# Mixture-of-experts stages with GELU: from every token through all eight experts, to tiles of tokens dispatched to two experts each

**Profiler page.** How to read it: one execution, slowest core, us unless ns; L and a number is a source line. 1 busy time by engine, 2 the same in 40 slices (tenths; PEclk the granted TensorE clock), 3 DMA queues, 4 the chain that set the end, 5 groups by cost and what they waited for, 6 DMA issues and landing times. The chain is left out here.

```text
span 1389.3 us, 26829 instructions
## 1 busy us (share of the span) xinstructions
PE 1105.4 (80%) x9728; PEld 712.6 (51%) x9728; DVE 939.3 (68%) x2104; ACT 775.9 (56%) x1511; POOL 754.5 (54%) x659
## 2 busy tenths in 40 slices
PE   5899998588888888688999969553688888884783
PEld 4677775122222222266788746322566666654562
DVE  7867867777777776478777723456578888885332
ACT  6868864136565666677877714236555665541231
POOL 4876686643332321188667661623378888781322
PEclk9999999559898979899999989775779999875896
DMA  8200000301211110011000012103311111101122
GB/s 238 67 17 1 1 1 0 61 6 26 31 31 31 32 31 0 1 61 61 1 1 1 0 60 67 51 6 119 81 38 39 41 39 40 32 14 67 58 78 65
DMA packets 92154, 55.39 MB, mean 40 GB/s; under 512 B 54253, under 2 KB 85749, under 8 KB 91128
## 3 DMA queue, kind: packets, MB, share of 16 engines
q1 hardware_dynamic: 89975, 49.48, 13.4%
q0 software_dynamic: 2048, 4.20, 1.0%
HBM read 31.06 MB, written 14.20 MB: 33 GB/s over the span
## 5 line engine op out<-in xcount | busy, mean ns | idle before, releaser
L1606 POOL TENSOR_TENSOR arena<-arena 128x512 f32<-128x512 f32 x126 | 214.7, 1724 | 87.0 <-ACT arena L1326 35.8
L1643 POOL TENSOR_TENSOR hr<-arena,hr 128x512 fp32r<-128x512 f32 x128 | 183.2, 1439 | 63.3 <-ACT hr L1226 61.8
L782 PE MATMUL ps<-xp,wup 128*128 128x512 f32 x768 | 196.3, 406 | 15.2 <-POOL wup L1617 8.5
L1326 ACT ACTIVATE arena<-ps 128x512 f32<-128x512 f32 x256 | 142.9, 597 | 108.1 <-PE ps L1029 103.7
L782 PE MATMUL ps<-hr,wdn 128*128 128x512 f32 x768 | 196.1, 404 | 8.2 <-issue 5.5
L1226 ACT ACTIVATE arena<-ps 128x512 f32<-128x512 f32 x256 | 160.0, 625 | 75.7 <-PE ps L782 75.4
L1282 ACT ACTIVATE arena<-ps 128x1024 f32<-128x1024 f32 (+1 forms) x192 | 149.1, 810 | 89.9 <-PE ps L935 88.7
L1892 DVE TENSOR_TENSOR hr<-arena,hr 128x512 fp32r<-128x512 f32 x128 | 132.3, 1048 | 74.3 <-ACT hr L1226 74.1
L782 PEld LDWEIGHTS ps<-xp,wup 128*128 128x128 f32 x768 | 147.2, 195 | 49.4 <-POOL wup L1617 10.7
L2025 DVE TENSOR_TENSOR arena<-arena,ps 128x1024 f32<-128x1024 f32 x189 | 154.2, 857 | 18.1 <-PE ps L1042 17.7
L782 PEld LDWEIGHTS ps<-hr,wdn 128*128 128x128 f32 x768 | 143.7, 189 | 39.0 <-issue 11.2
(11 more groups left out here) (239 smaller groups left out, 1885.0 us busy)
## 6 DMA issues: line engine op xcount, KB each, us to landing
arena<-up_dram SPq DMA_DIRECT2D x16, 256.0 KB, 3.0
arena<-dn_dram SPq DMA_DIRECT2D x16, 256.0 KB, 3.4
ys_rows<-arena SPq DMA_DIRECT2D x8, 320.0 KB, 2.5
arena<-up_dram SPq DMA_DIRECT2D x2, 1024.0 KB, 4.8
arena<-dn_dram SPq DMA_DIRECT2D x2, 1024.0 KB, 6.9
arena<-xs_rows SPq DMA_DIRECT2D x4, 512.0 KB, 4.8
b_parts<-arena SPq DMA_DIRECT2D x1, 1536.0 KB, 5.1
dt_parts<-arena SPq DMA_DIRECT2D x1, 1536.0 KB, 6.4
```

The source lines that it names most:

```text
L782: mm = e.matmul(out, left(a), right(b), start=(first and n == 0), stop=(last and n == 2))
L1326: e.activation(to, ps[:, 4 + n % 2, :].rearrange("p (d m t) -> p t m d", d=DBK, t=TU), ACT.Exp, scale=-1.0).then_inc(SC["decay_ready"], 1)
L1606: e.tensor_tensor(hsf[t % 3][:, cols], decayf[u % 2][:, t4 * W + cols.start:t4 * W + cols.stop], hsf[(t - 1) % 3][:, cols], ALU.mult).then ...
L1643: e.tensor_tensor(hr[:, i % 2, 1, fc, :], hid[:, i % 2, fc, :], hr[:, i % 2, 0, fc, :], ALU.subtract).then_inc(MX["rest_pool"], 1)
```

**Old kernel.**

| what | value |
|---|---|
| time, median of 3 runs | 1359.68 us (1359.09 to 1371.06) |
| span of the profiled execution (its own time, under the profiler) | 1389.3 us |
| TensorE (matmul) busy | 1105.4 us, 80% of the span |
| TensorE weight loads busy | 712.6 us, 51% |
| VectorE busy | 939.3 us, 68% |
| ScalarE busy | 775.9 us, 56% |
| GpSimd busy | 754.5 us, 54% |
| mean granted TensorE clock | 0.860 of full speed |

**Computes.**

```python
x = x + 0.5 * L0_ffn(layernorm(x))     # stage a: GELU mixture   <- changed
x = x + L0_attn(layernorm(x))          # stage b: causal attention, 16 heads of 8
x = x + 0.5 * L0_ffn(layernorm(x))     # stage c: GELU mixture   <- changed
x = x + 0.5 * L1_ffn(layernorm(x))     # stage d: ReLU mixture, one expert per token
x = x + L1_attn(layernorm(x))          # stage e: selective scan
x = x + 0.5 * L1_ffn(layernorm(x))     # stage f: ReLU mixture

def L0_ffn(x):                         # E = 8 experts, hidden width 512
    probs = softmax(x @ router_w + router_b)
    top_w, top_idx = top_k(probs, 2)
    comb = sum(top_w[..., None] * one_hot(top_idx, 8), axis=1)
    out = 0
    for e in range(8):
        h = gelu(x @ expert_up[e].T)                    # 128 -> 512
        out = out + comb[:, e:e+1] * (h @ expert_down[e].T)   # 512 -> 128
    return out
```

**Modification.** Stages a and c use the dispatch of the ReLU stages, with two experts for each token. For each batch of 1024 tokens: the top two experts are picked and slots counted (`gpick`, `gcount`, `gslots`); 16 indirect DMAs scatter each token's row twice; 23 tiles of 128 rows (`NTG = 2*8 + 8 - 1`) are fetched. For each tile TensorE turns it, makes 4 up and 4 down matmuls of 128 columns in plain float32 with the one expert's weights; ScalarE copies the turned rows and does one gelu over 128x512; VectorE copies the expert's up weights (128x512) to a double buffer and the tile's output out of PSUM. The outputs are stored, 16 indirect DMAs gather them, and VectorE adds them to `x` with their weights (`gadd`, 16 operations of 128x128). The splitting of weights and activations, the dense routing weights and the block sums go.

The second batch's addition, norm and projections are placed in the opening of attention; the routing of stage c's first batch in attention's last unit. Stage d runs as two halves, with the second batch's addition, norm, routing and scatter (`between`) after the first batch's tiles.

```diff
+TOP = 2
+NTG = TOP * HT + E - 1
+GLOADS = ((0, 2), (2, 8), (8, 16), (16, NTG))
+GSTORES = ((0, 8), (8, 16), (16, 20), (20, NTG))
+GKEEP = (16, 16)
...
         def gelu_tasks(st, nxt):
...
+                before = [k for b in range(B) for k in rows_of(st, b) + [t(w, b) for w in GROUTED]]
+            else:
+                before = []
+                vector.update({0: [t("stats", 2)], 2: [t("norm", 2), t("stats", 3)], 4: [t("norm", 3)], 7: [t("gpick", 1)],
+                               10: [t("gslots", 1)]})
...
         def relu_tasks(st, nxt):
...
+            if st is relus[0]:
+                before = [t(w, 0) for w in ROUTED]
+                between = [(gelus[1], "gadd", 1)] + rows_of(st, 1) + [t(w, 1) for w in ROUTED]
+                runs = ((0, NTL), (NTL, B * NTL))
...
+        second_tasks = [(gelus[0], "gadd", 1)] + rows_of(stage_of["attention"], 1) + [(stage_of["attention"], "qkv", 1)]
...
         def gelu_mixture_tensor(e, st, nxt):
...
-                    for fc in range(nf):
-                        at_least(e, MX["act_done"], st["act"] + (i - 1) * nf + fc + 1)
-                        products(ps[:, fc, :], lambda a: wup[:, a, k, fc * P:(fc + 1) * P],
-                                 lambda b: xp[:, b, bass.ts(tb, TB)], True, True).then_inc(MX["up_done"], 1)
...
+            for s in range(B * NTG + 2):
+                n = st["ghalf"] * NTG + s
+                if s < B * NTG:
...
+                    at_least(e, GT["xT_ready"], n - 1)
+                    e.transpose(ps[:, 2 + n % 2, 0:P], gxt[b][:, i, :], ident[:]).then_inc(GT["t1_done"], 1)
+                if 1 <= s <= B * NTG:
+                    n1 = n - 1
+                    b1, i1 = divmod(s - 1, NTG)
+                    of[s - 1] = e.value_load(gexpert_of[0:1, b1, i1:i1 + 1], min_val=0, max_val=E - 1)
+                    e.wait_ge(GT["xT_ready"], n1 + 1)
+                    e.wait_ge(GT["weight_copied"], n1 + 1)
+                    at_least(e, GT["act_done"], n1 - 1)
+                    for c in range(nf):
+                        mm = e.matmul(ps[:, n1 % 2, c * P:(c + 1) * P],
+                                      gwup[:, n1 % 2, c * P:(c + 1) * P],
+                                      gxT[:, n1 % 2, :], start=True, stop=True)
+                    mm.then_inc(GT["up_done"], 1)
+                if s >= 2:
+                    n2, ex = n - 2, of[s - 2]
+                    e.wait_ge(GT["act_done"], n2 + 1)
+                    at_least(e, GT["y_copied"], n2 - 1)
+                    for c in range(nf):
+                        mm = e.matmul(ps[:, 4 + n2 % 2, 0:P], ghT[:, n2 % 2, c * P:(c + 1) * P],
+                                      wdn[:, bass.ds(ex, 1), c, :].rearrange("p e d -> p (e d)"), start=(c == 0), stop=(c == nf - 1))
+                    mm.then_inc(GT["y_done"], 1)
...
         def gelu_mixture_scalar(e, st, nxt):
...
+                    e.copy(gxT[:, n % 2, :], ps[:, 2 + n % 2, 0:P]).then_inc(GT["xT_ready"], 1)
...
+                    e.activation(ghT[:, n1 % 2, :], ps[:, n1 % 2, :], ACT.Gelu).then_inc(GT["act_done"], 1)
...
             def gelu_mixture_vector(e, st, nxt):
...
+                        e.tensor_copy(gwup[:, n % 2, :], wup[:, bass.ds(ex, 1), :].rearrange("p e f -> p (e f)")
+                                      ).then_inc(GT["weight_copied"], 1)
...
+                        e.tensor_copy(gxt[b2][:, i2, :], ps[:, 4 + n2 % 2, 0:P]).then_inc(GT["y_copied"], 1)
...
+            def gelu_scatter(m, b):
+                if m == 0:
+                    e.wait_ge(rows_clear[b], CLEAR)
+                e.wait_ge(GT["slots_ready"], B * m + b + 1)
+                for k in range(TOP):
+                    for i in range(HT):
+                        e.indirect_dma_start(scratch[f"xs{b}"], bass.IndirectOffsetOnAxis(ap=gslot_of[:, b, k, i:i + 1], axis=0),
+                                             xn[:, b * HT + i, :], None).then_inc(grows_moved[b], 16)
...
+                elif what == "gadd":
+                    e.wait_ge(grows_moved[g], GMOVE * (2 * m + 2))
+                    for k in range(TOP):
+                        for i in range(HT):
+                            xs = x[:, g * HT + i, :]
+                            e.scalar_tensor_tensor(out=xs, in0=gyg[g][:, k, i, :], scalar=gweight[:, g, k, i:i + 1], in1=xs,
+                                                   op0=ALU.mult, op1=ALU.add).then_inc(GT["added"], 1)
```

More of the change, by code:

```diff
@@ L332, in opening_tasks, with rows_of @@
             return [(st, w, g) for g in blocks for w in tasks_of(st)]
[L334 to L342, removed]
+        def rows_of(st, b):
+            return [(st, w, g) for g in range(b * NTB // B, (b + 1) * NTB // B) for w in tasks_of(st)]
@@ L344, in gelu_tasks @@
+        GROUTED = ["glogits", "gpick", "gcount", "gslots"]
+        ROUTED = ["rlogits", "rpick", "rcount", "rslots"]
         def gelu_tasks(st, nxt):
             t = lambda w, g: (st, w, g)
-            before = [t("stats", 0), t("norm", 0), t("round", 0), t("turn", 0), t("logits", 0), t("round", 1), t("shift", 0),
-                      t("setup", 0), t("route", 0), t("choose", 0), t("split", 0), t("stats", 1)]
-            before = [b for b in before if b not in early_tasks]
             tensor, scalar, vector = {}, {}, {}
-            def place(at, engine, *tasks):
-                engine.setdefault(at, []).extend(tasks)
@@ L356, in gelu_tasks @@
-            early = [(what, g) for _, what, g in early_tasks if st is after[0]] if after else []
+            weights = [t("gweights", b) for b in range(B)]
             if st is gelus[0]:
[L358 to L380, removed]
@@ L405, in relu_tasks @@
             along[B * NTL + 2] = [t("add", n) for n in range(HT)]
             if nxt:
-                along[B * NTL + 2] += [(nxt, w, g) for g in range(NTB // B) for w in tasks_of(nxt)]
-            return before, along
+                along[B * NTL + 2] += rows_of(nxt, 0)
+            return before, between, runs, along
         AT = {k: sem(f"att_{k}") for k in (
@@ L493, in opening @@
         def opening():
-            yield from [("s", 0, n) for n in range(NSB)]
+            second = {6: (0, 1), 10: (2,), 11: (3, 4), 15: (5,), 16: (6,), 20: (7,)}
+            for n in range(NSB):
+                yield ("s", 0, n)
+                yield from [("second", 0, k) for k in second.get(n, ())]
             yield from [("returned", 0, n) for n in range(NRE)]
+        second_tasks = [(gelus[0], "gadd", 1)] + rows_of(stage_of["attention"], 1) + [(stage_of["attention"], "qkv", 1)]
+        assert len(second_tasks) == 8
         closing = [("pv", -1, NST - 1), ("ocopy", -1, 1), ("oturn", -1, 1)]
@@ new lines, in _, with clear @@
+            sp.dma_start(tables[:], t_in["tables"].partition_broadcast(P)).then_inc(route_in, 16)
+            sp.dma_start(before_f, t_in["before"]).then_inc(route_in, 16)
+            def clear(b):
+                for i0, i1 in ((0, 8), (8, 16), (16, NTG)):
+                    sp.dma_start(scratch[f"xs{b}"][i0 * P:i1 * P, :].rearrange("(i p) d -> p i d", p=P),
+                                 zeros[:, 0:i1 - i0, :]).then_inc(rows_clear[b], 16)
+            sp.dma_start(x[:, HT:NT, :], x_dram[:, HT:NT, :]).then_inc(x_in, 16)
@@ new lines, in _, with gelu_fetch @@
+            sp.wait_ge(pool_step, 1)
+            clear(0)
+            for ex in range(0, E, 2):
+                sp.dma_start(wup[:, ex:ex + 2], t_in["up0"][:, ex:ex + 2]).then_inc(weights_in, 16)
+                sp.dma_start(wdn[:, ex:ex + 2], t_in["dn0"][:, ex:ex + 2]).then_inc(weights_in, 16)
+            def gelu_fetch(m, b):
+                sp.wait_ge(grows_moved[b], GMOVE * (2 * m + 1))
+                if m == 1 and b == 0:
+                    sp.wait_ge(AT["max_done"], NSB * NU)
+                    sp.wait_ge(AT["st_done"], 2 * NST * (NU - 1))
+                if m == 1 and b == 1:
+                    sp.wait_ge(AT["proj_added"], NTB)
+                for g, (i0, i1) in enumerate(GLOADS):
+                    sp.dma_start(gxt[b][:, i0:i1, :], scratch[f"xs{b}"][i0 * P:i1 * P, :].rearrange("(i p) d -> p i d", p=P)
+                                 ).then_inc(xt_in[b][g], 16)
@@ L837, in relu_mixture_tensor @@
             nf = F1 // P
-            before, along = relu_tasks(st, nxt)
+            before, between, runs, along = relu_tasks(st, nxt)
             for task in before:
@@ L962, in unit_tensor @@
                     task_tensor(e, *early_tasks[n])
+                elif what == "second":
+                    if second_tasks[n][1] == "qkv":
+                        for i in range(ST_, NT):
+                            qkv_tile(e, i)
+                        e.wait_ge(AT["qkv_taken"], 2 * (NT - ST_))
+                    else:
+                        task_tensor(e, *second_tasks[n])
                 elif what == "oturn":
@@ new lines, in relu_mixture_scalar @@
+            for first, last in runs:
+                if first > 0:
+                    for task in between:
```

(74 more changed lines are left out.)

877 lines of the change are left out of this document (342 added, 535 removed).

**Effect.** Run time went down by 5.4%.

The changed kernel takes 1290.23 us (median of 4 runs, 1285.27 to 1291.97) against 1359.38 us: 0.9455 of the kernel before, 95% interval 0.9402 to 0.9508. On a second chip the same pair gave 0.9396 (0.9352 to 0.9440). All ratios compare fast executions alone, since now and then one of the same kernel runs over one per cent longer at a lower granted clock.

A forecast was written before the change was run, and what follows sets the result against it. TensorE was taken to bound the kernel where the change acts. Savings of 45 us (stage a), 10 (pads) and 40 (stages c and d), less 22 in attention, gave 73 us: 1360 to about 1287 us, between 1245 and 1335.

The forecast's parts named there:

- TensorE bounds a tile: GELU stages: TensorE sets a tile's time; VectorE and ScalarE need about 1 us of a tile each and stay behind.
- A tile takes 3.0 us, 138 us for a stage: GELU stages: sixteen pieces take 2.56 us, transpose and gaps about 0.45 us; 46 tiles make a stage.
- First tile at 62 us: Stage a: norms and routing until about 38 us, scatter and fetch until 62 us, then tiles until 200 us.
- Attention's pads, cleared early, save 10 us: After stage a: clearing the pads early saves about 10 us, on top of the stage's 45 us.
- Attention takes 10 us more at its opening and 12 us more at its end: Attention: 10 us for the second batch's addition and norm, about 12 us for the scatter ahead of stage c.
- Stage d, 135 us for its two halves: Stage d: 53 us for the first batch's routing, dispatch and tiles, and 82 us for the second's.
- The sum: Whole kernel: 45 + 10 - 22 + 40 = 73 us saved, from 1360 to about 1287 us.
- The way to a slower kernel: GELU tiles: unhidden round, half-clock TensorE, 4.3 us a tile, 120 us more, about 1407 us; slower by over 1%: chance 0.07.
- 55, -22, 40 and 0: Stage a with pads saves 45 and 10 us, attention loses 22, stages c and d save 40; no term for the rest.

The follow-up runs named there:

- second trace: The kernel before, unchanged, traced again beside the changed kernel on the second chip: 1371.57 us (one run), span 1369.7 us, against 1389.3 us in its first trace.

**Why the prediction was right, and what in it was not.**

The kernel became faster because the two GELU stages do less on TensorE. Before, every token went through all eight experts, 768 matmuls of 512 columns in a stage, and TensorE was busy for 201 of the 218 us from the first to the last, at a granted clock of 0.98. After, only 46 tiles of 128 rows go through one expert each, and a tile's 17 pieces of 128 columns (each float32 matmul shows as two) need 1.90 us where nothing hinders them; the stages take 107.6 and 114.4 us as they are.

It is the number of rows that pays, and not the plain float32 products in place of the split ones. In the kernel before, a step of 24 matmuls for 512 rows takes 5.69 us from one start to the next (its up products, x12, in two steps that follow each other):

```profile
144.33 2.88 PE L782 MATMUL ps<-xp,wup 128*128 128x512 f32 x12
...
150.02 2.88 PE L782 MATMUL ps<-xp,wup 128*128 128x512 f32 x12
```

That is 1.42 us for 128 rows at one expert, against 1.90 us in a tile; but a stage has 46 such units of work now, and had 128. No run makes only one of the two changes, so this rests on the two traces.

The two stages, up to the first score of attention and up to the first ReLU tile, became 73.3 and 95.8 us shorter. Dispatch returned 84.7 us of these 169.1 us: 25.3 us in attention's opening, 14.0 us between attention and stage c, 39.5 us in stage d and 5.9 us in attention's body, which is within what that part varies by itself (277.0 to 291.4 us for the same code). With 4.5 us more behind stage d, 79.9 us remain in the spans of the second chip, and 69 us in the medians first measured.

Point by point:

- **TensorE bounds a tile: right.** With two of the four up products made twice, four more pieces in every tile, the tiles cost 32.0 us more, 0.111 us a piece in a free tile, while 55 us more of gelu on ScalarE cost 4.3 us.
- **A tile takes 3.0 us, 138 us for a stage: mis-sized.** A free tile takes 1.90 us, and the stages took 107.6 and 114.4 us, 54 us less for both. The step that failed was the scaling of a group's length. Four pieces of the last ReLU stage took 0.64 us from the first start to the last end, and I multiplied that by four. But such a length has the run of the last piece in it, 0.27 us, which the next group overlaps: eight pieces take 1.06 us, or seven intervals of 0.111 us and 0.28 us at the end. The interval is what adds up: 16 of them are 1.78 us and not the 2.56 us I used, and the transpose and gaps, put at 0.45 us, came to 0.12 us. The figure for a ReLU tile beside it, 1.79 us, holds, as it was taken from start to start.
- **A free tile is not the whole stage.** The prediction had no term for waits inside the stage, which took back 47 us of the 101 us that 92 tiles at 3.0 us were too dear. 46 times 1.90 us would be 87 us; the rest is 20 and 27 us. About 12 and 13 us of these are TensorE's waits before the up products, all for VectorE's copy of the weights, behind other VectorE work (5.22 us at a time behind 16 additions) or, in stage a, beside GpSimd's. In stage c 2.5 us more are waits for gelus behind table loads. The remainder is time in which TensorE is busy longer, with the tile behind each long wait at the half clock. With the weight copy on ScalarE stage a's tiles took 97.7 us and stage c's 113.7 us, as before; with the output copy on ScalarE, which lets VectorE run ahead, both stages together became 12.9 us shorter.
- **First tile at 62 us: 12 us too late.** It came at 50.3 us. Scatter took 20 us, as said, but began at 25 us, since norms and routing took 25 us and not 38.
- **Attention's pads, cleared early, save 10 us: wrong.** The step from the last product of stage a to attention's first score is 28.7 us and was 30.4 us. The prediction took the clearing to be on the path of the kernel before, and it was not: the pads were ready at 238.0 us, 10.2 us before VectorE came to the splitting that needs them. They are on the path only behind the new gathers: with the clearing put there, VectorE waited 12.45 us for it and the first score came 10.5 us later. The early place avoids a new cost and gains nothing.
- **Attention takes 10 us more at its opening and 12 us more at its end: 25.3 and 14.0 us.** The opening was priced too low: besides the 4.4 us of additions and the norms, the second batch's projections took TensorE 8.1 us at a granted clock of 0.66, where the first batch's took 5.4 us, with the score maxima on VectorE waiting 8.35 us for it, and GpSimd waited 14.8 us for the additions before it could set up the values.
- **Stage d, 135 us for its two halves: right.** From the last GELU product to the end of the second batch's gather it took 134.0 us. It costs more than before because between its halves no tile runs for 35 us. The sum for both stages was added up wrongly by 2 us: 138 + 53 + 82 is 273 and not 275.
- **The sum: 1287 us against 1290.23 us, by errors that cancel.** Tiles and opening were 54 + 12 = 66 us too dear. Against that, attention's opening and end cost 39 us and not 22 (17 us), its body and the parts behind stage d were 10 us longer where I had nothing, and the marks of the kernel before were not like ones: stage a's last product came at 229.5 us and not at the 245 us I used (15.5 us), the step from there to attention's first score shrank by 1.7 us only, from 30.4 to 28.7 us, and not by 10 (8 us, the pads), and stage d before was 9.5 us shorter in its second trace than in the one I read. 73 + 66 - 17 - 10 - 15.5 - 8 - 9.5 = 79 us, close to the 79.9 us of the spans. Taken between like marks the terms are 73, -45, 56 and -4 us, where I had 55, -22, 40 and 0.
- **The way to a slower kernel did not come.** It needed a tile of 4.3 us with TensorE at the half clock. Through the tiles the granted clock was 0.95 and 0.96 of full.

The division between engines, VectorE for the outputs and ScalarE for rows and gelu only, is not where the gain comes from. With the output copy moved to ScalarE the kernel took 1268.4 us, 0.9263 of the kernel before, where the changed kernel has 0.9455 and 0.9396 on two chips.

Left open: stage c's tiles stay 18 us over 46 free ones even in that kernel. ScalarE changes tables there for each norm of the second batch, 1.28 us a time. The Trainium skill, page "ScalarE: Activation LUTs", section "What ACT_TABLE_LOAD costs", gives 1283 ns for a load; the trace agrees, with 1.28 us in each. The page adds about 1380 ns of drain to it, and here the trace does not agree: a load that starts at 568.51 us is followed by the next activation at 569.80 us. A norm without that table was not tried.

**What to carry to other kernels.**

Add up a pipelined engine's work by the interval from start to start, and measure a stage between marks that mean the same in both kernels. In a loop bound by TensorE, look at which engine feeds its next operand and what stands ahead of that in program order: taking a 0.29 us copy away from VectorE made the tiles 12.9 us shorter, and the trace puts that down to the wait in it, which had held back the next weight copy. When dense work is replaced by dispatch, price the serial pieces around it (20 us for 16 indirect DMAs, 11 us of logits and routing, norms, a half-clock start) for each batch and each stage that now has to wait for a gather; here they took back nearly half of the gain. And before a step is priced as a gain because it moves earlier, look in the trace whether anything waited for it where it was.

**What the runs showed that was not expected.**

Attention's code is the same in all variants, but from its first to its last probability product it took either 277.0 to 277.6 us (5 traces) or 284.5 to 291.4 us (7 traces); the kernel before took 284.2 us. TensorE's granted clock goes with it; the changed kernel, then the one with the bias work moved to the front:

```profile
250.00:540.00 290.00, 244.88 (x1693) 74.05 (x1690) 202.51 (x674) 176.52 (x243) 84.43 (x173) 0.83 0.13 23
```

```profile
250.00:527.00 277.00, 229.13 (x1694) 69.33 (x1697) 201.11 (x672) 175.31 (x242) 84.55 (x172) 0.92 0.13 24
```

The same instructions run at a mean clock of 0.83 or 0.92 and take 13 us more or less. What decides it was not found. It is as large as the effects sought here: the kernel with the bias work moved has a span 11.9 us below the changed kernel's of the same chip (1277.9 against 1289.8 us), and all of it is attention's. The ratios of whole kernels carry this too. An edit of one stage has to be judged in that stage.

The norms of stage d, moved into its tiles, cost 5 to 7 us where 8 to 12 us of gain were expected: inside the tiles TensorE waits for them too, 3.38 us at a time, and the tiles around them run at the half clock.
